# Layer-one product split into high and low parts, fewer score transfers, one buffer less, new item order

## What was changed

Five things are changed. (1) H, one fp32 product of 512 columns, becomes three fp32r products: Wg0_hi with U_hi, Wg0_lo with U_hi, Wg0_hi with U_lo. ScalarE writes U_hi as it emptied U before, and a new VectorE item u writes U_lo from PSUM; it also empties the bank. (2) m1 lies in hn and no longer in U. (3) xm, the sum of residual and LSTM result, lies in x_res and has no buffer of its own, so the load of x_res for a group waits for the last out item of the stream's previous group, where it waited for T.1 of the previous group. (4) The score rows go out by four transfers of 16 rows and no longer by eight of 8 rows, and the transpose reads its source in another order. (5) START, LOOP and END have another order of items.

```diff
-    "A": """U.0 m.0-1 m.1-1 m.2-1 m.4-1 m.6-1 U.1 m.3-1 H.0 m.5-1 n.0+1 m.8-1 m.7-1 n.1+1 M.0 H.1 R.0 r.0 V.0-1 M.1
...
-        c.10 t.10 n.8+1 out.0-1 w.10 out.1-1 out.2-1 store.0-1 n.9+1 load.0+2 T.0 T.1 res.0+1""".split(),
+    "A": """m.0-1 m.1-1 m.4-1 U.0 U.1 u.0 u.1 m.2-1 m.6-1 H.0 H.1 m.8-1 M.0 m.3-1 m.5-1 R.0 r.0 M.1 g.0 R.1 add.0-1
...
+        f.10 n.8+1 i.10 out.0-1 out.1-1 out.2-1 o.10 c.10 res.0 t.10 w.10 n.9+1 store.0-1 T.0 load.0+2 T.1""".split(),
...
-        g.10 exp.1-1 q.10 n.9+1 i.10 o.10 H.0+1 f.10 out.1-1 c.10 t.10 M.0+1 out.2-1 U.1+1 w.10 T.0 T.1 m.0 m.1
...
-        w.0+1 w.1+1 h.0+1 load.0+2 l.0+1 h.1+1 l.1+1 V.0 g.2+1 o.2+1 res.0+1 m.5 m.7 i.2+1 t.2+1 w.2+1 m.9 h.2+1
...
+        u.0+1 exp.1-1 x.10 g.10 q.10 n.9+1 o.10 out.1-1 f.10 out.2-1 i.10 c.10 H.0+1 t.10 U.1+1 w.10 u.1+1 res.0
+        M.0+1 H.1+1 T.0 load.0+2 m.0 m.1 R.0+1 m.4 M.1+1 m.6 r.0+1 T.1 m.8 R.1+1 r.1+1 m.2 g.0+1 i.0+1 g.1+1
...
-EMPTIER = {"U": "act", "H": "dve", "M": "dve", "R": "dve", "T": "dve", "V": "act", "W": "act", "S": "dve",
+EMPTIER = {"U": "dve", "H": "dve", "M": "dve", "R": "dve", "T": "dve", "V": "act", "W": "act", "S": "dve",
...
+        Wg0_hi, Wg0_lo = (sb(n, [P, P], fp32r) for n in ("Wg0_hi", "Wg0_lo"))
...
-            S.xm = sb("xm_" + c, [P, COLS])
+            S.xm = S.x_res
...
-            S.U = sb("U_" + c, [P, COLS])
-            S.m1 = S.U
+            S.U, S.U_lo = (sb(n + c, [P, COLS], fp32r) for n in ("U_hi_", "U_lo_"))
+            S.m1 = S.hn
...
+                if g == 0:
+                    pe.wait_ge(Wg0_split, 1)
+                pe.wait_ge(S.U_hi_ready, g * 2 + k + 1)
+                U_hi, U_lo = half(S.U, k), half(S.U_lo, k)
+                mm(S.ps[b.bank][:, :], Wg0_hi[:, :], U_hi, start=True, stop=False)
+                mm(S.ps[b.bank][:, :], Wg0_lo[:, :], U_hi, start=False, stop=False)
                 wait_emptied(pe, S, block(f"U.{k}"))
-                mm(S.ps[b.bank][:, :], Wg0_sb, half(S.U, k), start=True, stop=True).then_inc(S.filled, 1)
+                mm(S.ps[b.bank][:, :], Wg0_hi[:, :], U_lo, start=False, stop=True).then_inc(S.filled, 1)
...
+            elif kind == "u":
+                b = block(f"U.{k}")
+                dve.wait_ge(S.U_hi_ready, g * 2 + k + 1)
+                nc.vector.tensor_tensor(half(S.U_lo, k), S.ps[b.bank][:, :], half(S.U, k).bitcast(fp32), ALU.subtract)\
+                    .then_inc(S.emptied["dve"], 1)
...
                     dve.wait_ge(S.x_res_in, (g + 1) * 16)
-                    if g > 0:
-                        wait_emptied(dve, S, S.block["out.2", 2, g - 1])
...
-                nc.vector.transpose(S.turned[:, :], S.WhX[:, :, 0:QUARTER // GB]).then_inc(S.turned_ready, 1)
+                nc.vector.transpose(S.turned[:, :], S.WhX[:, :, 0:QUARTER // GB].rearrange("p b c -> p c b"))\
+                    .then_inc(S.turned_ready, 1)
...
-                pool.wait_ge(S.rows_out, (g + 1) * 128)
+                pool.wait_ge(S.rows_out, (g + 1) * 64)
...
             if g > 0:
-                wait_emptied(sp, S, S.block["T.1", 1, g - 1])
+                wait_emptied(sp, S, S.block["out.2", 2, g - 1])
             sp.dma_start(by_batch(S.x_res[:, :]), x_v[:, group(S, g), :]).then_inc(S.x_res_in, 16)
...
-            for n in (S1, S2):
-                for r in range(0, P, QUARTER):
-                    sp.dma_start(to[n, :, r:r + QUARTER], S.turned[r + n:r + QUARTER:QUARTER // GB, :])\
-                        .then_inc(there, 16)
+            scores = score_rows[S.s, 0:2].rearrange("n b t -> (n b) t")
+            for r in range(0, P, QUARTER):
+                sp.dma_start(scores[:, r:r + QUARTER], S.turned[r:r + 2 * GB, :]).then_inc(there, 16)
```

More of the change, by code:

```diff
@@ L69 @@
 START = {
[L70 to L85, removed]
+    "A": """n.0 n.1 n.2 n.4 n.6 n.3 n.5 n.7 n.8 U.0 u.0 H.0 n.9 M.0 U.1 R.0 u.1 r.0 load.0+1 H.1 M.1 n.0+1 g.0 R.1
+        r.1 g.1 i.0 t.0 i.1 o.0 t.1 w.0 h.0 n.1+1 o.1 l.0 w.1 h.1 l.1 g.2 o.2 n.2+1 n.4+1 i.2 n.6+1 t.2 x.3 w.2
+        h.2 l.2 n.3+1 q.3 g.3 f.3 i.3 c.3 t.3 o.3 w.3 h.3 l.3 g.4 o.4 i.4 t.4 n.8+1 w.4 h.4 l.4 x.5 g.5 q.5 i.5
+        f.5 c.5 o.5 t.5 w.5 h.5 x.6 l.5 g.6 q.6 n.5+1 f.6 i.6 o.6 c.6 t.6 w.6 h.6 l.6 g.7 i.7 t.7 o.7 n.7+1 w.7
+        x.8 h.7 l.7 g.8 q.8 o.8 i.8 f.8 c.8 t.8 w.8 h.8 x.9 l.8 g.9 q.9 i.9 f.9 n.9+1 o.9 c.9 t.9 load.0+2 w.9
+        h.9 l.9 x.10 q.10 g.10 f.10 i.10 o.10 c.10 t.10 w.10 T.0 T.1""".split(),
@@ new lines @@
+    "B": """n.0 n.1 n.4 n.6 bias.0 n.8 bias.2 n.2 n.3 n.5 n.7 bias.1 U.0 u.0 n.9 H.0 M.0 U.1 u.1 bias.3 R.0 H.1 r.0
+        M.1 split.1 split.2 R.1 r.1 split.3 g.0 o.0 load.0+1 i.0 t.0 n.0+1 g.1 w.0 n.1+1 i.1 t.1 h.0 o.1 n.4+1
+        l.0 w.1 h.1 l.1 split.4 g.2 n.6+1 n.2+1 i.2 o.2 n.3+1 t.2 n.8+1 w.2 h.2 l.2 n.5+1 x.3 g.3 q.3 bias.4 f.3
+        i.3 n.7+1 n.9+1 o.3 c.3 t.3 w.3 U.0+1 h.3 l.3 u.0+1 U.1+1 g.4 u.1+1 i.4 t.4 H.0+1 o.4 H.1+1 w.4 x.5 h.4
+        l.4 g.5 q.5 f.5 o.5 i.5 x.6 c.5 t.5 w.5 h.5 l.5 load.0+2 q.6 g.6 f.6 o.6 i.6 c.6 t.6 w.6 h.6 l.6 M.0+1
+        g.7 i.7 t.7 o.7 w.7 h.7 l.7 x.8 g.8 q.8 o.8 f.8 i.8 c.8 M.1+1 t.8 w.8 h.8 l.8 x.9 g.9 q.9 o.9 f.9 i.9
+        x.10 c.9 t.9 w.9 h.9 l.9 g.10 q.10 f.10 i.10 R.0+1 c.10 R.1+1 o.10 r.0+1 t.10 r.1+1 w.10 T.0 T.1 g.0+1
+        g.1+1 m.0 o.0+1 i.0+1 m.1 m.2 t.0+1 m.4 i.1+1 w.0+1 o.1+1 t.1+1 m.6 m.8 h.0+1 w.1+1 V.0 h.1+1 l.0+1
+        l.1+1 g.2+1 o.2+1 m.3 m.5 i.2+1 t.2+1 x.3+1 m.7 m.9 w.2+1 h.2+1 l.2+1 g.3+1 q.3+1 f.3+1 i.3+1 c.3+1
+        t.3+1 o.3+1 V.1 W.0 w.3+1 h.3+1 W.1 l.3+1 W.2 g.4+1 o.4+1 i.4+1 turn.0 rows.0 t.4+1 w.4+1 x.5+1""".split(),
@@ L96 @@
[L96 to L99, removed]
-        g.10 exp.1-1 q.10 n.9+1 i.10 o.10 H.0+1 f.10 out.1-1 c.10 t.10 M.0+1 out.2-1 U.1+1 w.10 T.0 T.1 m.0 m.1
-        R.0+1 m.4 m.6 H.1+1 r.0+1 m.2 m.8 M.1+1 R.1+1 r.1+1 g.0+1 g.1+1 i.0+1 m.3 t.0+1 o.0+1 o.1+1 i.1+1 t.1+1
-        w.0+1 w.1+1 h.0+1 load.0+2 l.0+1 h.1+1 l.1+1 V.0 g.2+1 o.2+1 res.0+1 m.5 m.7 i.2+1 t.2+1 w.2+1 m.9 h.2+1
-        store.0-1 l.2+1 x.3+1 g.3+1 q.3+1 o.3+1 V.1 f.3+1 i.3+1 c.3+1 t.3+1 w.3+1 W.0 W.1 h.3+1 W.2 l.3+1 turn.0
-        rows.0 g.4+1 o.4+1 i.4+1 t.4+1 w.4+1 x.5+1""".split(),
+    "A": """m.0-1 m.1-1 m.4-1 U.0 U.1 u.0 u.1 m.2-1 m.6-1 H.0 H.1 m.8-1 M.0 m.3-1 m.5-1 R.0 r.0 M.1 g.0 R.1 add.0-1
+        r.1 o.0 i.0 g.1 n.0+1 o.1 t.0 i.1 m.7-1 t.1 V.0-1 w.0 w.1 h.0 m.9-1 W.0-1 h.1 l.0 l.1 n.1+1 g.2 o.2
+        n.2+1 V.1-1 n.3+1 i.2 n.4+1 t.2 w.2 x.3 h.2 l.2 g.3 q.3 f.3 o.3 i.3 c.3 W.1-1 W.2-1 n.5+1 add.1-1 t.3
+        turn.0-1 w.3 h.3 l.3 g.4 o.4 i.4 t.4 w.4 rows.0-1 h.4 l.4 x.5 q.5 g.5 o.5 f.5 i.5 c.5 mask.0-1 t.5 w.5
+        h.5 l.5 top.0-1 x.6 g.6 q.6 f.6 i.6 c.6 o.6 n.6+1 t.6 w.6 h.6 l.6 mask.2-1 g.7 o.7 top.1-1 i.7 t.7
+        mask.3-1 x.8 w.7 n.7+1 turn.1-1 h.7 l.7 tops.0-1 g.8 q.8 o.8 f.8 i.8 c.8 x.9 leaky.0-1 t.8 w.8 leaky.1-1
+        h.8 l.8 g.9 mask.1-1 sub.0-1 f.9 q.9 i.9 c.9 exp.0-1 sub.1-1 o.9 t.9 w.9 h.9 x.10 exp.1-1 l.9 g.10 q.10
+        f.10 n.8+1 i.10 out.0-1 out.1-1 out.2-1 o.10 c.10 res.0 t.10 w.10 n.9+1 store.0-1 T.0 load.0+2 T.1""".split(),
@@ new lines @@
+    "B": """h.4 l.4 g.5 add.0-1 q.5 o.5 f.5 i.5 c.5 t.5 w.5 n.0+1 h.5 n.1+1 l.5 x.6 n.4+1 mask.0-1 g.6 mask.2-1 f.6
+        q.6 i.6 c.6 o.6 add.1-1 t.6 w.6 h.6 mask.3-1 l.6 top.0-1 g.7 i.7 o.7 t.7 w.7 top.1-1 x.8 h.7 turn.1-1
+        l.7 q.8 g.8 n.6+1 o.8 f.8 i.8 c.8 n.2+1 mask.1-1 t.8 leaky.0-1 x.9 w.8 h.8 tops.0-1 l.8 sub.0-1 q.9
+        n.3+1 g.9 exp.0-1 n.8+1 f.9 i.9 c.9 n.5+1 o.9 out.0-1 leaky.1-1 sub.1-1 t.9 w.9 U.0+1 n.7+1 h.9 l.9
+        u.0+1 exp.1-1 x.10 g.10 q.10 n.9+1 o.10 out.1-1 f.10 out.2-1 i.10 c.10 H.0+1 t.10 U.1+1 w.10 u.1+1 res.0
+        M.0+1 H.1+1 T.0 load.0+2 m.0 m.1 R.0+1 m.4 M.1+1 m.6 r.0+1 T.1 m.8 R.1+1 r.1+1 m.2 g.0+1 i.0+1 g.1+1
+        t.0+1 m.3 i.1+1 o.0+1 t.1+1 w.0+1 o.1+1 h.0+1 w.1+1 V.0 store.0-1 l.0+1 h.1+1 l.1+1 m.5 m.7 g.2+1 o.2+1
+        i.2+1 t.2+1 w.2+1 h.2+1 l.2+1 x.3+1 m.9 g.3+1 q.3+1 f.3+1 i.3+1 c.3+1 t.3+1 o.3+1 w.3+1 V.1 W.0 h.3+1
+        W.1 l.3+1 W.2 g.4+1 o.4+1 turn.0 i.4+1 t.4+1 rows.0 w.4+1 x.5+1""".split(),
@@ L105 @@
 }
 END = {
[L107 to L121, removed]
-}
@@ L123 @@
[L123 to L130, removed]
@@ L131 @@
-END_TURNS = ("BAABAABAAAAABBAAAABAABABAABAABBABBBBAAAAAABBBAAAAAAAAABBBAAAAABBBBBAAAABBBBAAABBABABBBAABAAAAABBABAB"
-             "BABABBABAAAABAAAAAABAABBBAAABBABAABAAAAAABABBABAABBBABAABBAABBBAAABABBABBAAAABAAAABABAAABBAAABABABAA"
-             "AAABBAAABABAAABAAAABAAABBBBABAAAAAAAABAABBAABAABAABAAABBAABABABBBBAAABBBAAAABAABAAAABBAABBABAAAAA")
+    "A": """U.0 m.0-1 m.1-1 U.1 m.4-1 u.0 u.1 H.0 H.1 m.6-1 m.8-1 m.2-1 M.0 M.1 V.0-1 R.0 r.0 R.1 m.3-1 m.5-1 r.1
+        o.0 g.0 m.7-1 i.0 m.9-1 g.1 t.0 o.1 i.1 add.0-1 t.1 w.0 V.1-1 W.0-1 h.0 w.1 W.1-1 h.1 l.0 W.2-1 l.1
+        turn.0-1 g.2 o.2 i.2 t.2 w.2 h.2 l.2 x.3 rows.0-1 mask.0-1 mask.2-1 g.3 q.3 f.3 o.3 mask.1-1 i.3 c.3 t.3
+        w.3 h.3 l.3 g.4 add.1-1 top.0-1 i.4 o.4 t.4 w.4 h.4 x.5 l.4 top.1-1 g.5 q.5 f.5 o.5 i.5 turn.1-1 c.5 t.5
```

(39 more changed lines are left out.)

## The computation

```python
h = relu(layernorm(x))
# first layer: a two-step graph net, then recurrent windows
h = relu(einsum('ts,bsh->bth', adj, h @ Wg0 + bg0))     # "first graph layer"
h = relu(einsum('ts,bsh->bth', adj, h @ Wg1 + bg1))
for p in 1, 2, 3, 4:                                    # LSTM over windows of p rows
    last = lstm_last(Wih[p-1], Whh[p-1], ..., windows(h, p))
    h = h.at[:, last row of each window].set(last)
x = x + h
# second layer: graph attention
h  = relu(layernorm(x)); Wh = h @ W
e  = leaky_relu(s1[:, :, None] + s2[:, None, :])        # s1 = Wh @ a1, s2 = Wh @ a2
x  = x + softmax(where(adj == 0, -inf, e)) @ Wh
```

## Where the time went without the edit

| what | value |
|---|---|
| median of 3 runs | 734.3 us (732.06 to 736.8) |
| the profiled execution | 734.34 us, span 732.5 us |
| TensorE (PE) busy | 711.8 us, 97% of the span |
| VectorE (DVE) busy | 647.8 us, 88% |
| ScalarE (ACT) busy | 596.1 us, 81% |
| GpSimd (POOL) busy | 140.9 us, 19% |
| granted TensorE clock, mean | 0.994 |

### Profiler output for the unedited kernel

One profiled execution on the slowest core, in us unless ns is written; L12 is line 12 of the kernel. 1 busy time (PEld: TensorE's weight loads), 2 busy tenths in 40 slices (PEclk: granted clock), 3 DMA queues, 4 the chain that ended last, 5 costly groups with the idle time before them and its releaser, 6 DMA issues.

```text
span 732.5 us, 13986 instructions
## 1 busy us (share of the span) xinstructions
PE 711.8 (97%) x4674; PEld 641.3 (88%) x4674; DVE 647.8 (88%) x1908; ACT 596.1 (81%) x1345; POOL 140.9 (19%) x248
## 2 busy tenths in 40 slices
PE   7999999999999999999999999999999999999986
PEld 4888989998988989799898899899998898988975
DVE  4978888999888999889899898899988899878998
ACT  4876886978969699696988969798896978987754
POOL 2102011123140420404112141211313021020020
PEclk9999999999999999999999999999999999999999
DMA  8110104213543233614444234622355323365212
GB/s 253 47 30 1 54 5 115 62 57 62 168 120 84 64 91 109 144 58 89 115 113 110 68 60 128 160 59 59 59 163 132 81 62 70 102 153 108 59 30 59
DMA packets 88967, 65.26 MB, mean 89 GB/s; under 512 B 4800, under 2 KB 83008, under 8 KB 88896
## 3 DMA queue, kind: packets, MB, share of 16 engines
q1 hardware_dynamic: 84432, 49.20, 23.7%
q0 software_dynamic: 4032, 14.68, 10.9%
q10 hardware_dynamic: 432, 0.48, 0.3%
HBM read 41.11 MB, written 8.56 MB: 68 GB/s over the span
## 4 chain that ended last, share of the span: by engine, by line
PE 40%; DVE 23%; ACT 16%; SPq 8%; DMA 6%; issue 4%; POOL 3%; DVEq 0%; POOLq 0%
SPq L966 7%; ACT gates_a L637 4%; PE ps_a L513 4%; PE ps_a L525 4%; DMA x_norm_a<-in_x 4%; PE ps_a L514 4%; ACT hn_b L606 3%; ACT gates_b L637 3%; PE ps_b L513 3%; PE ps_b L525 3%; PE ps_b L514 3%; PE ps_b L538 2%; PE ps_b L452 2%; PE ps_b L539 2%; PE ps_b L546 2%
## 5 line engine op out<-in xcount | busy, mean ns | idle before, releaser
L637 ACT ACTIVATE gates_a<-ps_a,bias 128x256 f32<-128x256 f32 (+2 forms) x312 | 156.9, 564 | 34.3 <-PE ps_a L546 25.6
L637 ACT ACTIVATE gates_b<-ps_b,bias 128x256 f32<-128x256 f32 (+2 forms) x312 | 158.4, 564 | 26.1 <-PE ps_b L546 23.0
L513 PE MATMUL ps_a<-h_hi_a,W_hi 128*128 128x256 f32 (+2 forms) x312 | 106.9, 356 | 0.1
L513 PE MATMUL ps_b<-h_hi_b,W_hi 128*128 128x256 f32 (+2 forms) x312 | 104.5, 347 | 1.2 <-DVE xo_b L861 0.6
L514 PE MATMUL ps_b<-h_hi_b,W_lo 128*128 128x256 f32 (+2 forms) x312 | 99.0, 329 | 0.0
L514 PE MATMUL ps_a<-h_hi_a,W_lo 128*128 128x256 f32 (+2 forms) x312 | 98.4, 328 | 0.0
L525 PE MATMUL ps_b<-h_lo_b,W_hi 128*128 128x256 f32 (+2 forms) x312 | 73.1, 330 | 0.0
L525 PE MATMUL ps_a<-h_lo_a,W_hi 128*128 128x256 f32 (+2 forms) x312 | 72.9, 329 | 0.0
L538 PE MATMUL ps_b<-t_hi_b,W_hi 128*128 128x256 f32 (+2 forms) x192 | 64.4, 341 | 4.8 <-DVE t_hi_b L797 4.8
L513 PEld LDWEIGHTS ps_b<-h_hi_b,W_hi 128*128 128x128 f32 x312 | 58.9, 189 | 8.4 <-DVE h_lo_b L749 1.2
L513 PEld LDWEIGHTS ps_a<-h_hi_a,W_hi 128*128 128x128 f32 x312 | 58.9, 189 | 7.9 <-issue 2.1
(11 more groups left out here) (179 smaller groups left out, 1792.9 us busy)
## 6 DMA issues: line engine op xcount, KB each, us to landing
x_res_b<-in_x SPq DMA_DIRECT2D x8, 512.0 KB, 7.3
x_res_a<-in_x SPq DMA_DIRECT2D x8, 512.0 KB, 6.4
x_norm_b<-in_x SPq DMA_DIRECT2D x7, 512.0 KB, 5.9
x_norm_a<-in_x SPq DMA_DIRECT2D x7, 512.0 KB, 5.3
hn_b<-maskT SPq DMA_DIRECT2D x7, 512.0 KB, 3.6
hT_b<-mask SPq DMA_DIRECT2D x7, 512.0 KB, 3.6
hT_b<-score_rows POOLq DMA_DIRECT2D x7, 512.0 KB, 7.1
hn_b<-score_rows POOLq DMA_DIRECT2D x7, 512.0 KB, 5.3
```

The costliest lines, as they stand in the source:

```text
L513: mm(ps, W_hi[:, p - 1, 0, c], x_hi, start=True, stop=False)
L637: nc.scalar.activation(S.gate[scratch(k)][:, gate, 0:w], S.ps[b.bank][:, 0:w], ACT.Tanh, bias=bias[:, c:c + 1], scale=1.0 if gate == G els ...
```

## Timing with the edit

The kernel needs nearly the same time, 0.36% more.

The changed kernel takes 734.6 us (median of 20 runs, 732.7 to 738.0) against 732.5 us of the kernel before (20 runs): a ratio of 1.0036, 95% interval 1.0023 to 1.0050. It is slower by 2 us, where the forecast was 729 us, a gain of 5.4 us on the 734.3 us of three runs. The profiled execution took 732.7 us, the shortest of the 20, and the one of before 734.3 us, above its median; so the two spans (730.8 and 732.5 us) point the other way, and the traces are read for where the waits are, not for their length.

What follows compares the result with a forecast made beforehand. The prediction took TensorE to bound the kernel where H lies. From 734.3 us it took 5.4 for the H split and 1 for the new order, and added 1 for the x_res load: 729 us, range 720 to 741.

Steps and rivals of the forecast that it cites:

- TensorE bounds the loop: In a loop stretch TensorE is busy 98.24 of 100 us, so time taken off it should come out of the total.
- under 2 us per 100: In the loop, the share TensorE has left to give, used to count the new order's gain as 1 us at most.
- the four transfers are worth nothing: Score rows: four fewer issues of 0.60 us per group end an attention wait that the other stream covers; nothing counted.
- 2.4 us earlier scores per group: Score rows: four issues of 0.60 us fewer per group bring scores about 2.4 us earlier in 14 groups.
- the new order brings up to 1 us: Order of items: a gain of 1 us at most, against a third H product that must wait for u.
- VectorE has room for u: VectorE in the loop: 32 items u of 0.65 us, 21 us in all, raise it from about 90% to about 93%.
- TensorE's saving of 5.4 us: H product: each half falls from 0.86 to 0.69 us, saving 0.17 us, 32 times, 5.4 us in all.
- The late load of x_res: Before T.0: VectorE waits 1 to 2 us in part of 14 groups, mostly hidden, a loss of about 1 us.
- the forecast's worst case: x_res load: 14 waits of 2 us, half coming through, lose 14 us against 5.4 saved, giving 743 us.

## Looking back

### Why the prediction was wrong

**The outcome** is large effects of opposite sign that nearly cancel, with the split's saving small between them. From the kernel before, step by step as run: four score transfers in place of eight, alone, took 732.5 to 724.7 us (-7.8); then H as three products, with the low part of U left out and so without the u items, 721.1 us (-3.6); then the new order of items together with the shared buffer (xm lying in x_res), 731.9 us (+10.8); then the u items, in which VectorE writes the low part, 734.6 us (+2.7). The main cause of the missing gain is the new order: its 10.8 us, of which about 2.0 are the shared buffer's, nearly use up the 11.4 us that the transfers and TensorE's saving bring, and the u items turn the rest into a loss.

The steps depend on each other, so another sequence gives other prices. In the old order the u items cost 19.3 us (721.1 to 740.4), and with them in place the new order is 5.8 us faster than the old (740.4 to 734.6): it makes u cheap and the rest of the kernel dearer. The four transfers are worth 7.8 us alone, 2.7 us in the old order with the split (743.1 to 740.4) and 9.8 us in the new order (744.4 to 734.6). In either order tried, the split with u ends above the 724.7 us that the four transfers reach alone.

**That TensorE bounds the loop** was read from its 98 us busy in 100. That was wrong. With four transfers and nothing else the kernel became 7.8 us faster, with every TensorE product as before. In the six rounds of the loop the same matmuls were busy 517.2 of 522.1 us before and 514.0 of 514.0 us then, so the busy time held waits too. The forecast also set "under 2 us per 100" aside as little; over the six rounds that is up to 10 us, more than the 5.4 us it counted on. The chain of waits showed it beforehand: TensorE had 40% of it, and it ran through eight issues of the score rows, the GpSimd norm items behind their landing, and ScalarE; with four transfers TensorE had 90%, and only from there on does the step hold. The Trainium skill, "Perfetto Trace Analysis", section "Identifying the Most-Contended Engine", says that matmul busy share is not a good measure of how close a kernel is to its roofline. The traces agree that it misleads: 98% still left 7.8 us to be won without touching a product, and 99.8% in the changed kernel went with a longer time.

**That the four transfers are worth nothing**, since the other stream covers the wait, left out 7.8 us. The forecast of 2.4 us earlier scores per group was not the fault, but that nothing was counted for it: the wait was not covered, for the norm items of both streams stand behind it on GpSimd, and ScalarE waits for them.

**That the new order brings up to 1 us** is the step with the largest error, about 10 us. With the same three products and without u the kernel took 731.9 us in it and 721.1 us in the old order. Of these 10.8 us, giving xm its own buffer again gained 2.0 us in the whole change (732.6 us). The remaining 9 us or so are the order: without u the six rounds of the loop took 519.0 us in place of 511.0, and only 2.3 of these 8 us are recorded as idle time of TensorE; the rest is matmuls that take longer by their records. Which items cause it wasn't tried and stays open.

**That VectorE has room for u**, since it goes from 90 to 93% busy, was wrong in the old order. An operation of u's size there that nobody reads cost 8.4 us, and the real u, with TensorE waiting for it, 19.3 us. A mean share of 90% hides that LSTM steps follow each other through VectorE: with the unread operation TensorE waited six times, 2.2 us in all, for the high part of t in stream B, for which it never waited without that operation. The new order cut the price of u to 2.7 us, which the forecast had put at nothing.

**TensorE's saving of 5.4 us**, 32 times 0.17, has the right mechanism. H went from 0.86 to 0.69 us, and without the u items it gave 3.6 us in the old order. In the new one it gave 6.1 us (738.0 to 731.9), but the first of these figures is good to some 2 us only, so the two do not contradict each other.

**The late load of x_res** was put at a loss of 1 us, with waits mostly hidden in a part of 14 groups, and at 14 us in the forecast's worst case. It cost 2.0 us. The mechanism stands and the size is near: in the profiled execution VectorE waited for it once, 1.1 us, when a load took 6.2 us where the median is 4.5, and little of that wait was hidden, for its round was 1.2 us longer than the others.

Against the 732.5 us of twenty runs the forecast was -5.4 us and the outcome +2.1. The transfers brought 7.8 us more than counted; the order, u, TensorE's saving and the buffer brought 9.8, 2.7, 1.8 and 1.0 us less. That these cancel to 7.5 us is luck, and so is part of the rest: the forecast started from 734.3 us, 1.8 above the later median, which is why 729 us was only 6 us off.

### What to carry to other kernels

Where an engine is 97% busy by its records, read the chain of waits before pricing anything by its busy time: here the engine had 40% of the chain, and something else set the round. A high share does not show that nothing is lost, though: the changed kernel has TensorE on 85% of its chain at 734.6 us. Multiply what little idle share is left by the length of the loop before calling it small. Work moved from a full engine to one that is 90% busy is not free; look at the chain that it is put into, and try it as an operation that nobody reads. A new order of items is a change of its own and can cost more than what it was made to take in. Test the parts of a bundled change one by one, and in more than one combination: here the part that looked least, four transfers in place of eight, was worth more than all the others together, and alone it gives the fastest complete kernel of this study, 724.7 us.

### What the runs showed of the hardware

A score transfer of 1 KB was no cheaper to issue than one of 2 KB: in the kernel before, a 1 KB transfer of stream A took a median of 0.605 us on the issuing queue, and with four transfers in the old order one of 2 KB took 0.548 us, so halving the number about halved the queue's time. (The rows of the larger ones lie next to each other in the source, those of the smaller ones do not; which of the two matters was not tried.) The Trainium skill, "Perfetto Trace Analysis", section 'What "DMA-bound" means', names the issuing engine's sequencer as one thing that transfers can be bound by. The chain before, with eight issues in a row, agrees.

TensorE's recorded busy time is not a fixed price of its products: the same 3469 matmuls of six rounds were busy 517.2 us in the kernel before and 514.0 us with four transfers, both at a granted clock of 1.00. The same items in another order took it 511.0 us in the old order and 516.7 us in the new one, without u in both.
